# A fused embedding, decay-attention and quantised-FFN kernel: order of gathers, read-back and transposes in the row-tile loop

## The diff under test

- SyncE: `cat_shuffle` (write-out and read-back) is issued for row tile n + 2 in place of n + 1, with one more shuffle before the first `q_phase`.
- GpSimd: the gathers of the loop are for row tile c + 7 in place of c + 6, with one more gather before the first `q_phase`.
- TensorE: in row tiles t >= 2, `yq_transpose` (the quantised rows) stands behind `out_proj` in place of ahead of the token matmul of block 0.
- ScalarE: the high-half split of block 1 moves from the front of a row tile to the end of the row tile before; `xqT_copy` moves behind the splits of blocks 2 and 0.
- VectorE: the low-half split of block 1 and the transpose of block 2 stand ahead of `oT_split`; `decayed_k` stands ahead of two waits for stores.

```diff
--- before.py
+++ after.py
@@ -347,8 +347,8 @@
                     c, n = c0 + t, c0 + t + TM
                     if t <= 1:
                         cum_spread(b, c + 2)
-                    if more or nxt and t < TM - 1:
-                        cat_shuffle(b, n + 1)
+                    if more or nxt and t < 2:
+                        cat_shuffle(b, n + 2)
                     if t >= 2:
                         store(b, c - 2)
 
@@ -361,6 +361,7 @@
                 sp.dma_start(wo_stage[k], Wo[k * P:(k + 1) * P, :]).then_inc(wo_in, 16)
             load_weights(NSTG + 3 * KD, NW)
             cat_shuffle(0, TM)
+            cat_shuffle(0, TM + 1)
             q_phase(0, 0, False)
             with sp.Fori(0, NB - 1) as b:
                 a_phase(b, 0, True, True)
@@ -487,12 +488,12 @@
                         layer(b, n - 1)
                     if t < TM - 1:
                         decay_mask(b, c + 1)
-                    if more or nxt and t < 2:
-                        gather(b, c + 6, 0, 1)
+                    if more or nxt and t < 1:
+                        gather(b, c + 7, 0, 1)
                     if t >= 1:
                         layer2(b, c - 1)
-                    if more or nxt and t < 2:
-                        gather(b, c + 6, 1, NG)
+                    if more or nxt and t < 1:
+                        gather(b, c + 7, 1, NG)
                     if c % TS != TS - 1:
                         pool.wait_ge(st_hi, states(b, c + 1))
                         pool.tensor_tensor(st[:, 1, :], st32[:, :, :].rearrange("p h f -> p (h f)"), st[:, 0, :],
@@ -518,6 +519,7 @@
                 gather(0, c + 2)
                 rms(0, c)
                 layer(0, c)
+            gather(0, TM + 2)
             q_phase(0, 0, False)
             with pool.Fori(0, NB - 1) as b:
                 a_phase(b, 0, True, True)
@@ -766,8 +768,6 @@
                     pe.wait_ge(o32_ok, tiles(b, c - 1 if nxt else c - 2))
                     scores(b, c, nxt)
                     on_transpose(b, c - 1)
-                    if t >= 2:
-                        yq_transpose(b, c - 2)
                     if nxt:
                         if t >= 2:
                             pe.wait_ge(h0_ok, tiles(b, n - 2))
@@ -777,6 +777,8 @@
                     elif t == 3:
                         pe.wait_ge(out_ok, tiles(b, c - 3))
                     out_proj(b, c - 1, mmb)
+                    if t >= 2:
+                        yq_transpose(b, c - 2)
                     attend(b, c, nxt)
                     if t < TM - 1 and (c + 1) % TS != TS - 1:
                         k_transpose(b, c + 1)
@@ -963,10 +965,8 @@
                         mean_square(b, n - 1)
                     if t >= 1:
                         oT_split(b, c - 1)
-                    if nxt:
-                        cat_split(b, n, 1 if t >= 1 else 2)
-                    if t >= 2:
-                        xqT_copy(b, c - 2)
+                    if nxt and t == 0:
+                        cat_split(b, n, 2)
                     act.wait_ge(p32_ok, tiles(b, c))
                     copy(pT[:, 0, :], p32[:, :], ACT.Copy).then_inc(p_hi, 1)
                     if t < TM - 1:
@@ -975,6 +975,8 @@
                         cat_split(b, n, 2)
                     if nxt and t < TM - 1:
                         cat_split(b, n + 1, 0)
+                    if t >= 2:
+                        xqT_copy(b, c - 2)
                     act.wait_ge(att_mm, tiles(b, c))
                     if c % TS != 0:
                         for h in range(H):
@@ -989,6 +991,8 @@
                         kd_split(b, c + 1)
                     if nxt and t >= 1:
                         xn_split(b, n - 1)
+                    if nxt and t < TM - 1:
+                        cat_split(b, n + 1, 1)
                     if t >= 1:
                         round_y(b, c - 1)
                     if nxt and t == TM - 1:
@@ -1247,19 +1251,19 @@
                         log_decay_end(b, c0)
                     if j == 4:
                         decay_sums(b, c0)
+                decayed_k(b, c0)
                 if c0 == TS:
                     dve.wait_ge(stored[0], dmas(b, c0 - 2, 2, 16))
                     dve.wait_ge(stored[1], dmas(b, c0 - 1, 2, 16))
-                decayed_k(b, c0)
 
             def a_phase(b, c0, nxt, more):
                 for t in range(TM):
                     c, n = c0 + t, c0 + t + TM
-                    if t >= 1:
-                        oT_split(b, c - 1)
                     if nxt and t >= 1:
                         cat_split(b, n, 1)
                         cat_transpose(b, n, 2)
+                    if t >= 1:
+                        oT_split(b, c - 1)
                     dve.wait_ge(sc_mm, tiles(b, c))
                     dve.wait_ge(dec_ok, tiles(b, c))
                     V.scalar_tensor_tensor(p32[:, :], score_bank(c, nxt)[:, :], SP / SQ ** 2, dec[:, :, :].rearrange("p h i -> p (h i)"),
```

## The program it belongs to

```python
cat = concat([uni[ids], ngram[hash2(ids)], ngram[hash3(ids)]], -1)   # 8192 x 1536, gathered rows
h = rms(cat @ W + b) * norm_w                                        # token embedding
x = layernorm(h)
q, k, v = silu(x @ Wq), silu(x @ Wk), x @ Wv                         # 4 heads of 128
ld = log_sigmoid(x @ Wf)                                             # decay per row and head
# chunked: o = (q k^T * decay, causal) v + (q * exp(cum)) S ;  S = S * exp(tot) + (k * decay)^T v
h = h + (rms(o) * norm_attn) @ Wo
y = layernorm(h); beta = max|y| / 127 ; yq = round(y / beta)
h = h + (yq @ ternary(W_ffn)^T) * alpha * beta
```

## Where the time went without the edit

| quantity | value |
|---|---|
| median of 3 runs | 2041.6 us (2038.52 to 2047.63) |
| the profiled execution: its time / its span | 2045.55 us / 2043.8 us |
| mean granted clock of TensorE, share of full speed | 0.914 |
| TensorE busy (matmuls) | 1638.8 us, 80% |
| VectorE busy | 1274.5 us, 62% |
| ScalarE busy | 887.3 us, 43% |
| GpSimd busy | 706.4 us, 35% |
| dynamic DMA queues, share of 16 engines' span | 23.7% + 8.6% |
| chain that ended last, by engine | VectorE 31%, TensorE 26%, ScalarE 16%, issue 12%, DMA 12% |

### Profiler output for the unedited kernel

One profiled execution on the slowest core, in us unless ns is written; L12 is line 12 of the kernel. 1 busy time (PEld: TensorE's weight loads), 2 busy tenths in 40 slices (PEclk: granted clock), 3 DMA queues, 4 the chain that ended last, 5 costly groups with the idle time before them and its releaser, 6 DMA issues.

```text
span 2043.8 us, 30112 instructions
## 1 busy us (share of the span) xinstructions
PE 1638.8 (80%) x10087; PEld 872.5 (43%) x10149; DVE 1274.5 (62%) x2170; ACT 887.3 (43%) x1870; POOL 706.4 (35%) x1026
## 2 busy tenths in 40 slices
PE   6868879787796878878788796877969789696885
PEld 3434444443443444444344444434434344343442
DVE  5557566575765757566575765657656476565754
ACT  3334444344443444434444443444444445343453
POOL 3135141441514425053341524315243251432422
PEclk9888979889898989989889898898989889798897
DMA  6234142432315233142342324323143331424110
GB/s 237 63 99 116 61 110 65 120 103 81 111 43 147 80 103 105 56 118 74 103 119 62 110 62 119 103 91 102 44 139 86 105 104 57 114 78 104 57 32 21
DMA packets 145233, 189.39 MB, mean 93 GB/s; under 512 B 11904, under 2 KB 104384, under 8 KB 145088
## 3 DMA queue, kind: packets, MB, share of 16 engines
q1 hardware_dynamic: 129672, 137.04, 23.7%
q0 software_dynamic: 15360, 50.34, 8.6%
q10 hardware_dynamic: 56, 0.00, 0.0%
HBM read 123.25 MB, written 64.09 MB: 92 GB/s over the span
## 4 chain that ended last, share of the span: by engine, by line
DVE 31%; PE 26%; ACT 16%; issue 12%; DMA 12%; SPq 2%; POOL 1%; DVEq 0%; ACTq 0%; POOLq 0%
DVE catB L1052 6%; DMA catq<-cat_scr 5%; DMA cat_scr<-cat 4%; DVE xn L1154 3%; DVE catT L1057 3%; DVE bst L1067 3%; ACT dec L914 3%; PE mmc L261 2%; PE mmc L262 2%; PE mmc L263 2%; DVE hbuf L1074 2%; ACT xn L883 2%; PE mma L261 2%; PE sco L261 2%; PE mma L262 2%
## 5 line engine op out<-in xcount | busy, mean ns | idle before, releaser
L1052 DVE STREAM_TRANSPOSE catB<-catq 128x512 f32<-128x512 f32 x180 | 196.4, 1091 | 160.4 <-DMA catq<-cat_scr 160.3
L457 POOL TENSOR_SCALAR_AFFINE_SELECT dec<-dec 128x512 f32<-128x512 f32 x64 | 40.9, 639 | 517.5 <-ACT dec L914 516.9
L865 ACT ACTIVATE catT<-catB 128x512 f16<-128x512 f32 x180 | 111.7, 621 | 234.7 <-DVE catB L1052 234.7
L1057 DVE SCALAR_TENSOR_TENSOR catT<-catB,catT 128x512 f16<-128x512 f32 x180 | 146.3, 813 | 100.7 <-ACT catT L865 100.7
L261 PE MATMUL sco<-qT,kT 128*128 128x128 f16 x248 | 51.5, 238 | 146.2 <-DVE o L1294 82.7
L261 PE MATMUL mma<-wt,catT 128*128 128x512 f16 x384 | 161.6, 421 | 5.9 <-ACT th L900 2.9
L261 PE MATMUL mmc<-wt,catT 128*128 128x512 f16 x384 | 163.5, 426 | 2.1 <-DVE catT L1048 2.1
L262 PE MATMUL mmc<-wt,catT 128*128 128x512 f16 x384 | 161.6, 421 | 0.0
L262 PE MATMUL mma<-wt,catT 128*128 128x512 f16 x384 | 160.7, 418 | 0.0
L263 PE MATMUL mmc<-wt,catT 128*128 128x512 f16 x384 | 159.7, 416 | 0.0
L263 PE MATMUL mma<-wt,catT 128*128 128x512 f16 x384 | 158.3, 412 | 0.0
(11 more groups left out here) (325 smaller groups left out, 4995.4 us busy)
## 6 DMA issues: line engine op xcount, KB each, us to landing
cat_scr<-cat SPq DMA_DIRECT2D x60, 768.0 KB, 3.3
catq<-cat_scr SPq DMA_DIRECT2D x240, 192.0 KB, 4.1
cumb<-cum_scr SPq DMA_DIRECT2D x64, 256.0 KB, 3.8
out_dram<-obuf SPq DMA_DIRECT2D x64, 256.0 KB, 2.0
k32T<-in_L_tok_W_dram SPq DMA_DIRECT2D x8, 256.0 KB, 6.6
cat<-n_L_tok_ngram_table_dram,idx_now POOLq DMA_INDIRECT x128, 3.6
cat<-L_tok_unigram_table_dram,idx_now POOLq DMA_INDIRECT x64, 4.1
vs<-in_L_tok_W_dram SPq DMA_DIRECT2D x4, 256.0 KB, 8.1
```

Source lines behind the costliest of these rows:

```text
L865: copy(catT[:, g, 0, :], catB_slot(c, g), ACT.Copy, scale=SW).then_inc(cat_hi[g], 1)
L1052: V.transpose(catB_slot(c, g).rearrange("p (q m i) -> p m q i", q=KD, m=4), catq[:, c % 2, :, g, :].rearrange("p m (j q) -> p m q j", q=KD ...
L1057: V.scalar_tensor_tensor(catT[:, g, 1, :], catB_slot(c, g), SW, catT[:, g, 0, :], ALU.mult, ALU.subtract).then_inc(cat_lo[g], 1)
```

## Measured

Change in run time: -9.3%.

The kernel after takes 1853.7 us (median of 4 runs, 1852.52 to 1857.61) against 2043.96 us before (4 runs): a ratio of 0.9074, 95% interval 0.9048 to 0.9101, so 190 us less. The profiled execution took 1857.61 us, the longest of the four, and its span is 1855.9 us.

A forecast was written before the change was run, and what follows sets the result against it. No engine is full where the change acts; a chain through several engines sets the pace. Gains of 139.6 + 65 - 15 = 190 us give 1852 us, range 1800 to 1925.

The forecast's parts named there:

- the 139.6 us: First row tile of a macro tile: TensorE's idle time before its next scores, 82.7 + 56.9 us, counted as gained.
- the deduction: 15 us taken off the gain for partial waits, because the next read-back becomes tight.
- The tight read-back: Next read-back, complete at 1002.4 us; its user moves forward from 1016.4 to about 1003 us.
- The rival that the wait would only move to the next row tile and end slower: Read-back wait moves to tile 1, GpSimd delays probabilities' low halves 1.5 us per macro tile: about 2065 us; slower 0.04.
- The filled wait of VectorE: Tiles 1 to 3: block 1's split and transpose fill VectorE's wait for ScalarE's copy, about 1.5 us in 45 tiles: 65 us.
- The transposes of the quantised rows: TensorE's 118.9 us wait for these rows mostly moves to the attention-output projection, needing the same ScalarE queue; nothing counted.

## Looking back

### Why the prediction was right

**The main cause of the 190 us.** It is the earlier read-back of the gathered rows. Four row tiles of 128 rows make a macro tile. Before, the write-out and read-back for the second of them stood behind a decay broadcast in SyncE's order. SyncE's issues in one macro tile of the kernel before (start, us, instruction):

```profile
987.02 0.32 SPq L328 DMA_DIRECT2D cumb<-cum_scr  x1
987.74 0.32 SPq L305 DMA_DIRECT2D cat_scr<-cat  x1
```

The broadcast (`cumb`) was issued only at 987.02 us, the write-out right behind it, and the read-back was complete at 1002.4 us. VectorE stood idle for such read-backs 15 times, 160.3 us in all. With the gathers and the read-back moved forward alone, that wait was 0.0 us and the kernel took 1899.1 us: 145 of the 190 us. With all the rest of the change and not this, it took 2017.5 us: 27 us gained.

**What of that wait lay on the path.** The prediction said: not VectorE's 160.3 us, but the 139.6 us for which TensorE had nothing to do before its next scores; then it took 15 us off for new waits. VectorE's masking of the scores marks each row tile. From its start in row tile 0, the first of a macro tile, to its start in row tile 1, summed over 15 macro tiles, the kernel after takes 144.9 us less, and the kernel with the read-back moved alone 144.5 us less. The choice of TensorE's wait was right and the deduction was wrong: no wait for the next read-back came. In every second macro tile, seven in all, the two match closely: 82.7 us of TensorE's waits, 81.0 us gained by the read-back alone. In the other eight it was 56.9 us of waits and 63.5 us gained, and what made the difference there stays open. TensorE also gained some clock. Before, its first scores behind one of these gaps (start, us, instruction, idle before it), and the 1.4 us in which it made the scores there (the stretch's busy us by engine, then the granted clock):

```profile
1007.17 0.27 PE L261 MATMUL sco<-qT,kT 128*128 128x128 f16 x1 [12.07 <-DVE o L1294]
```

```profile
1007.10:1008.50 1.40, 1.33 (x13) 1.36 (x14) 1.12 (x2) 1.40 (x4) 1.28 (x2) 0.50 0.05 14
```

After, in the scores of the like row tile:

```profile
910.90:912.10 1.20, 1.20 (x18) 1.17 (x17) 1.05 (x2) 1.20 (x4) 0.90 (x2) 1.00 0.95 195
```

Behind 12.07 us of idleness the granted clock was 0.50, that is 1.2 GHz; with the gap gone it was 1.00, 2.4 GHz. In this macro tile the read-back alone gained 11.84 us, no more than the gap, so the clock is not seen to lift the gain above the wait there. What the clock is worth was not measured alone.

**The tight read-back.** The prediction feared that the next read-back, complete 14.7 us after its write-out was issued, would come just too late, because the transpose that uses it moves forward by 13.5 us to within 1 us of it. That transpose moved by 11.3 us: it stood 28.52 us behind the masking of tile 0 before and 17.26 us after. VectorE waited for a read-back once, 0.6 us. The rival that the wait would only move to the next row tile and end slower is refuted.

**The filled wait of VectorE.** The prediction counted 1.5 us in each of 45 row tiles, 65 us, for the low-half split and the transpose that VectorE now does while ScalarE copies the attention output. The mechanism is right: with VectorE's old order put back alone, the kernel took 1895.7 us, 42 us longer. The intervals from tile 1 to 2 and from tile 2 to 3 grew by 45 us, 1.5 us each time, to what they are without the new order; from tile 3 to the next macro tile 5 us came back. The size was 18 us short, 47 us in place of 65, because the interval from tile 0 to 1 gains nothing (187.9 us, and 188.6 with the old order). The traces show why in every second macro tile. VectorE of the kernel after there (start, us, instruction, idle before it):

```profile
912.59 3.05 DVE L1061 SCALAR_TENSOR_TENSOR catT<-catB,catT 128x512 f16<-128x512 f32 x1 [0.63 <-ACT catT L867]
915.56 1.07 DVE L1056 STREAM_TRANSPOSE catB<-catq 128x512 f32<-128x512 f32 x1
```

GpSimd in the same stretch:

```profile
912.81 1.16 POOL L499 TENSOR_TENSOR st<-st 128x512 f16<-128x512 f32 x1
913.93 1.15 POOL L463 TENSOR_TENSOR kd<-kd 128x512 f16<-128x512 f32 x1
```

The split, 0.69 us undisturbed, takes 3.05 us: it ends 0.6 us after the second of GpSimd's two subtractions. Seven of the 180 splits take about 3.06 us so, and two 2.2 to 2.3 us. With VectorE's old order it starts behind the attention output's split and meets only the end of them:

```profile
931.34 0.69 DVE L1143 SCALAR_TENSOR_TENSOR oT<-tra,oT 128x512 f16<-128x512 f32 x1 [1.73 <-ACT oT L879]
931.95 1.35 DVE L1061 SCALAR_TENSOR_TENSOR catT<-catB,catT 128x512 f16<-128x512 f32 x1
```

So VectorE waits 0.63 us in place of 1.73, which saves 1.1 us, and the split takes 3.05 us in place of 1.35, which loses 1.7: the interval is 13.2 us against 12.7 with the old order. The Trainium skill, "SBUF — State Buffer", section "Who interferes with whom", says that a VectorE instruction with two inputs in SBUF contends with a GpSimd instruction that reads SBUF; the trace agrees, 3.05 against 0.69 us. That GpSimd costs tile 1 its gain is read from the traces; no run moved those two instructions. In the other eight macro tiles the interval is 0.6 us shorter than with the old order (11.93 against 12.49 us on average) and not 1.5; why stays open.

**The transposes of the quantised rows.** The prediction counted nothing for TensorE's 118.9 us of waiting before them, since the projection behind them needs the same ScalarE queue. That is what happened: the wait became one of 114.4 us at the projection, and with the transposes alone put back to their old place the kernel took 1849.5 us, no slower than 1853.7.

**The parts without a number.** The prediction gave none to `decayed_k`, which VectorE now does ahead of its waits for two stores. Two of VectorE's waits before (total us, times, longest us):

```profile
DVE p L1265 <- issue: 21.5, 6, 3.7
...
DVE kd L1198 <- DMA out_dram<-obuf: 15.3, 7, 2.7
```

And after:

```profile
DVE p L1269 <- issue: 35.6, 6, 6.3
```

The 15.3 us in front of `decayed_k` are gone, and the wait in front of the masking, which now stands right behind the stores' waits, grew by 14.1 us: the wait moved. ScalarE's new order, which the prediction said allows VectorE's, was not run alone, so that it is needed is not shown. All but VectorE's new order took 1895.7 us and the earlier read-back alone 1899.1, so without that order the moves of ScalarE, TensorE and `decayed_k` together bring some 3 us, within the intervals of the two (0.926 to 0.9291 and 0.9281 to 0.9312 of the time before).

**The sum.** The terms were 139.6 + 65 - 15 = 190 us, and measured were 145 + 47 = 192 us in the three intervals, against 188 over the profiled span. That the total agrees more closely than its terms is luck: the filled wait came 18 us short, while the deduction of 15 us matched no wait and the first row tile gained 5 us more than TensorE's waits.

### What to carry to other kernels

When a producer's wait shows up behind one step in every round, look at what its queue was held by: here a write-out and read-back of 14.7 us stood behind a broadcast in SyncE's order, and issuing it one row tile earlier gave three quarters of the gain. Price such a wait by the idle time of the engine that ends the stage (139.6 us of TensorE gave 144.5 with the read-back moved alone), not by the longest wait in the list (160.3 us). Ask of every other wait whether the next instruction needs the same producer; then it may only move (118.9 us moved to the projection, nothing gained). Work put into a gap can lose its gain to what runs beside it.

### What the runs showed that was not expected

A low-half split of VectorE's, 0.69 us undisturbed, took 3.05 us beside two GpSimd subtractions of 1.16 us each, although it had started 0.22 us ahead of the first; it ended 0.6 us after the second and did not get between the two. When it started, GpSimd was still at the issue of a gather (911.84 us, 0.95 us long), so that it came first is not shown. And gains bought apart did not add up: 145 us for the earlier read-back alone, 27 us for all the rest without it, 190 us together, because VectorE, sped up without the earlier read-back, ran into a second wait for it in row tile 2 (30 waits in place of 15, the second ones 20.4 us in all).
